# Ternary weights quantised chunk by chunk, with each projection unit scaled in one VectorE operation

## The diff under test

The units are put in the order gate, up, projection of each chunk, and a projection unit now holds the 512 outputs of one chunk (128 hidden features x 512 outputs), so that one factor scales all of it in one operation of 128x512. GpSimd does the last two steps of the first two units in place of four, and takes the second tile's inverse root after them, not between them. The projection's matmuls read 512 contiguous columns in place of four pieces of 128. The number of units, the operations per unit ahead of the scaling and the matmuls stay the same. The host lays the units out in the new order.

```diff
--- before.py
+++ after.py
@@ -36,7 +36,7 @@
 SUB = TT // P
 DC = D // P
 HC = HID // P
-NU = 2 * HC + DC * DC
+NU = 3 * HC
 W_DMAS = 4
 LN_EPS = 1e-5
 RMS_EPS = float(np.finfo(np.float32).eps)
@@ -421,12 +421,10 @@
             sp.dma_start(k[slot * SLOT:slot * SLOT + SROWS, groups], rows[:, groups]).then_inc(self.k_in[part], 16)
 
 
-BLOCK = DC
-BLOCK_UNITS = 3 * BLOCK
 SLOTS_PER_CHUNK = 3
 LEADING = 7
 
-POOL_UNITS = 4
+POOL_UNITS = 2
 SUM_LAG, FACTOR_LAG, SCALE_LAG, DIFF_LAG, COMPARE_LAG, DROP_LAG, SIGN_LAG = 1, 2, 1, 2, 3, 4, 5
 RAW = 4
 MAGS, SCALES, SIGNS = 5, 3, 7
@@ -435,13 +433,12 @@
 
 def gate_up_unit(c, n):
 
-    return c // BLOCK * BLOCK_UNITS + 2 * (c % BLOCK) + n
-
-
-def project_units(c):
-
-    first = c // BLOCK * BLOCK_UNITS + 2 * BLOCK
-    return slice(first, first + DC)
+    return SLOTS_PER_CHUNK * c + n
+
+
+def project_unit(c):
+
+    return SLOTS_PER_CHUNK * c + 2
 
 
 
@@ -449,7 +446,7 @@
 
 
 def is_project(u):
-    return u % BLOCK_UNITS >= 2 * BLOCK
+    return u % SLOTS_PER_CHUNK == 2
 
 
 def first_layer(nc, units, squares, square, neg_half, wt, rows, xn, src, ones, ident, hidden_range, balance, load_weights,
@@ -671,14 +668,11 @@
                                             sgn[:, u % SIGNS, :], ALU.mult).then_inc(wts, 1)
                     return
 
-                for i in range(BLOCK):
-                    c = u // BLOCK_UNITS * BLOCK + i
-                    part = slice(i * P, (i + 1) * P)
-                    dve.wait_ge(hidden_range.sizing, c * hidden_range.STEPS + 5)
-                    last = nc.vector.scalar_tensor_tensor(out=wt[:, u, i, :], in0=kept[:, u % 2, part],
-                                                          scalar=hidden_range.inverse[:, c:c + 1],
-                                                          in1=sgn[:, u % SIGNS, part], op0=ALU.mult, op1=ALU.mult)
-                last.then_inc(wts, 1)
+                c = u // SLOTS_PER_CHUNK
+                dve.wait_ge(hidden_range.sizing, c * hidden_range.STEPS + 5)
+                nc.vector.scalar_tensor_tensor(out=wt[:, u].rearrange("p c n -> p (c n)"), in0=kept[:, u % 2, :],
+                                               scalar=hidden_range.inverse[:, c:c + 1], in1=sgn[:, u % SIGNS, :],
+                                               op0=ALU.mult, op1=ALU.mult).then_inc(wts, 1)
 
             def slot(n):
                 for lag, parts in ((FACTOR_LAG + 2, (3, 4)), (FACTOR_LAG + 1, (2,)), (FACTOR_LAG, (0, 1))):
@@ -846,10 +840,9 @@
 
             nc.gpsimd.memset(v[:, :, :, :, 1], 1.0).then_inc(ones_set, 1)
             pool.wait_ge(consts, 3)
+            pool.wait_ge(veps, 1)
+            inverse_root(rstd[:, 0, :], var_eps[:, 0, :], rstds)
             for u in range(POOL_UNITS):
-                if u < NTILE:
-                    pool.wait_ge(veps, u + 1)
-                    inverse_root(rstd[:, u, :], var_eps[:, u, :], rstds)
                 pool.wait_ge(keeps, u + 1)
                 pool.wait_ge(levels, u + 1)
                 after(pool, wts, u - 1)
@@ -858,6 +851,8 @@
                 pool.wait_ge(kepts, u + 1)
                 nc.gpsimd.tensor_tensor(wt[:, u].rearrange("p c n -> p (c n)"), kept[:, u % 2, :], sgn[:, u % SIGNS, :],
                                         ALU.mult).then_inc(wts, 1)
+            pool.wait_ge(veps, 2)
+            inverse_root(rstd[:, 1, :], var_eps[:, 1, :], rstds)
             for c in range(HC):
                 for t in range(NTILE):
                     r = 2 * c + t
@@ -936,7 +931,7 @@
             def project_part(t, c, s):
                 for part in (h_hi, h_lo):
                     last = nc.tensor.matmul((out0_ps, out1_ps)[t][s][:], part[t][:, place(t, c), s * P:(s + 1) * P],
-                                            wt[:, project_units(c), c % BLOCK, :],
+                                            wt[:, project_unit(c)].rearrange("p c n -> p (c n)"),
                                             start=(c == 0 and part is h_hi),
                                             stop=(c == HC - 1 and part is h_lo))
                 return last
@@ -945,7 +940,7 @@
 
                 if k == 0:
                     pe.wait_ge(hlos, 2 * c + 1)
-                    pe.wait_ge(wts, project_units(c).stop)
+                    pe.wait_ge(wts, project_unit(c) + 1)
                 for s in (2 * k, 2 * k + 1):
                     last = project_part(0, c, s)
                 if k == 1:
@@ -1708,12 +1703,9 @@
 
     a = {name.replace("L0_", ""): np.asarray(value) for name, value in inputs.items()}
 
-    gate_up = a["ffn_w_gate_up"].reshape(2, HC, P, D).transpose(1, 0, 2, 3).reshape(2 * HC, P, D)
-    proj = a["ffn_w_proj"].reshape(DC, P, DC, D).transpose(2, 0, 1, 3).reshape(DC * DC, P, D)
-
-
-    gate_up, proj = gate_up.reshape(DC, 2 * BLOCK, P, D), proj.reshape(DC, DC, P, D)
-    units = np.concatenate([gate_up, proj], axis=1).reshape(NU, P, DC, P).transpose(0, 3, 2, 1).reshape(NU, P, D)
+    gate_up = a["ffn_w_gate_up"].reshape(2, HC, P, DC, P).transpose(1, 0, 4, 3, 2)
+    proj = a["ffn_w_proj"].reshape(DC, P, HC, P).transpose(2, 3, 0, 1)[:, None]
+    units = np.concatenate([gate_up, proj], axis=1).reshape(NU, P, D)
     shared = {
         "units": units,
         "anchor": np.full((2, NG * T), ANCHOR, np.float16),
```

## What the kernel has to compute

```python
def ternary_quant(w_fp32, g=64):
    w = w_fp32.astype(bf16)
    w_g = w.reshape(-1, g)
    scale = clip(mean(abs(w_g), -1, keepdims=True), 1e-8, None)
    q = clip(round(w_g / scale), -1, 1)
    return (q * scale).reshape(w.shape)        # forward value

def ffn(x):                                    # w_gate_up 4096 x 512, w_proj 512 x 2048
    gate, up = split(x @ ternary_quant(w_gate_up).T)
    h = silu(gate) * up
    return rms_norm(h) @ ternary_quant(w_proj).T

x = x + 0.5 * ffn(layernorm(x))
x = x + attention(layernorm(x))                # 32 query heads, 8 key heads, width 16, rotary, softmax over 1024
x = x + 0.5 * ffn(layernorm(x))
```

## Where the time went without the edit

| | before |
|---|---|
| median of three runs | 609.65 us (609.38 to 612.21) |
| profiled execution | 611.75 us, span of its slowest core 609.9 us |
| spans of the eight cores | 597.1 to 609.9 us |
| PE, DVE, ACT, POOL busy | 86%, 69%, 54%, 32% of the span |

### One profiled run, no edit

How to read it: one execution, slowest core, us unless ns; L and a number is a source line. 1 busy time by engine, 2 the same in 40 slices (tenths; PEclk the granted TensorE clock), 3 DMA queues, 4 the chain that set the end, 5 groups by cost and what they waited for, 6 DMA issues and landing times. The chain is left out here.

```text
span 609.9 us, 8729 instructions; the slowest of 8 cores (597.1 to 609.9 us)
## 1 busy us (share of the span) xinstructions
PE 525.4 (86%) x3158; PEld 203.4 (33%) x3158; DVE 417.9 (69%) x686; ACT 326.5 (54%) x599; POOL 193.9 (32%) x173
## 2 busy tenths in 40 slices
PE   1478678788788899997898999999999995999997
PEld 0233233333333345555211222222222232444443
DVE  2999999999999947334259799999999008111112
ACT  4567675677577230112011699998988761333331
POOL 1446445546455442111332300010011003254443
PEclk9899999999999999999655699999999998899999
DMA  7412235123120010001921300000000000000001
GB/s 204 140 37 68 69 104 177 54 70 86 53 52 19 0 35 2 0 27 36 162 59 50 109 31 10 11 20 19 19 2 19 19 18 0 1 0 2 0 2 69
DMA packets 17899, 28.29 MB, mean 46 GB/s; under 512 B 2232, under 2 KB 6712, under 8 KB 17852
## 3 DMA queue, kind: packets, MB, share of 16 engines
q1 hardware_dynamic: 17856, 27.73, 16.6%
HBM read 22.15 MB, written 3.41 MB: 42 GB/s over the span
## 5 line engine op out<-in xcount | busy, mean ns | idle before, releaser
L1571 DVE TENSOR_REDUCE at_neg_max<-at_max_ps 128x1 f32<-128x1024 f32 x128 | 148.2, 1212 | 26.1 <-PE at_max_ps L1371 25.5
L1553 ACT ACTIVATE at_probs<-at_score_ps 128x512 f32<-128x512 f32 x256 | 138.9, 596 | 25.0 <-PE at_score_ps L1387 20.8
L1371 PE MATMUL at_max_ps<-scratch,at_q 48*128 48x512 f16 x256 | 89.2, 435 | 8.4 <-DVE at_neg_max L1571 6.0
L1387 PE MATMUL at_score_ps<-at_q,scratch 50*128 50x512 f16 x256 | 83.3, 397 | 1.2 <-DMA at_q<-at_max_parts 1.2
L1396 PE MATMUL at_out_ps<-at_probs,v 128*32 128x256 f32 x1024 | 82.1, 400 | 0.7 <-ACT at_probs L1553 0.4
L931 PE MATMUL f_up_ps<-late,wt 128*128 128x512 f16 x256 | 60.4, 379 | 13.6 <-DVE scratch L624 13.6
L931 PE MATMUL f_gate_ps<-late,wt 128*128 128x512 f16 x256 | 62.1, 386 | 6.1 <-DVE late L613 3.4
L1108 DVE SCALAR_TENSOR_TENSOR f_h<-f_up_ps,hr_factor,f_gate 128x512 f32<-128x512 f32 x16 | 12.0, 751 | 67.9 <-PE f_up_ps L1161 67.9
L865 POOL TENSOR_TENSOR f_h_lo<-scratch,f_h_hi 128x512 f16<-128x512 f32 x16 | 28.1, 1759 | 54.5 <-ACT f_h_hi L798 54.5
L875 POOL TENSOR_TENSOR scratch<-scratch 128x512 f32<-128x512 f32 x30 | 42.0, 1400 | 0.0
L905 PE MATMUL f_total_ps<-early,f_group 128*128 128x512 bf16 x48 | 19.3, 402 | 25.5 <-ACT early L775 20.4
(11 more groups left out here) (160 smaller groups left out, 872.1 us busy)
## 6 DMA issues: line engine op xcount, KB each, us to landing
early<-units SPq DMA_DIRECT2D x48, 256.0 KB, 2.7
rows<-x SPq DMA_DIRECT2D x2, 1024.0 KB, 11.1
w_qkv<-w_qkv_t SPq DMA_DIRECT2D x1, 1536.0 KB, 6.5
q_rows<-late SPq DMA_DIRECT2D x12, 128.0 KB
at_q<-q_rows SPq DMA_DIRECT2D x8, 192.0 KB, 3.4
scratch<-k_rows SPq DMA_DIRECT2D x2, 672.0 KB, 10.3
late<-w_o_t SPq DMA_DIRECT2D x1, 1024.0 KB, 6.7
late<-at_out SPq DMA_DIRECT2D x8, 128.0 KB, 2.7
```

The source lines that it names most:

```text
L1371: done = nc.tensor.matmul(max_ps[m % 2][:, half * QB:(half + 1) * QB], q[held, n, j // SLOTS, c * P:(c + 1) * P], k[held, n, half * QB:(ha ...
L1387: nc.tensor.matmul(score_bank((n, unit))[:], k[held, n, kc * P:(kc + 1) * P], q[held, n, j // SLOTS, :], start=True, stop=True, tile_posit ...
L1553: nc.scalar.activation(probs[:, kc % PBUF, ORDER[i], :], score_bank((n, unit))[:], ACT.Exp, scale=HD ** -0.5).then_inc(exps, 1)
L1571: nc.vector.tensor_reduce(neg_max[:, n % 2, column:column + 1], max_ps[m % 2][:], AX.X, ALU.max, negate=True).then_inc(maxed, 1)
```

## Timing with the edit

Run time went down by 2.6%.

| | before | after |
|---|---|---|
| median | 610.93 us (4 runs) | 595.15 us (594.29 to 596.42, 4 runs) |
| ratio | | 0.9737, 95% interval 0.9701 to 0.9774 |
| spans of the eight cores, profiled | 597.1 to 609.9 us | 580.0 to 594.3 us |
| first hidden value starts (mean of 8 cores) | 41.9 us | 37.4 us |
| last hidden value starts | 221.9 us | 204.4 us |

A forecast was written before the change was run, and what follows sets the result against it. VectorE was taken to bound the first layer's chunks. Scaling savings less 2 us for two more units left 5 to 27 us; with about a third of the stretch gone, 12 us less gave 598 us, range 587 to 606.

The forecast's parts named there:

- That VectorE sets the pace, with some 37 us before TensorE binds: First-layer chunks, 35 to 217 us: VectorE paces at 11.4 us a chunk, TensorE next at about 9.1, some 37 us away.
- The scalings' own time, 0.45 us a unit and 7 us in all: Projection scalings in the chunks: with stretch wholly kept, 1.13 - 0.68 = 0.45 us gained a unit, 7 us in all.
- the term for the other end of the range: Chunks: 64 small scalings at 659 ns, 42 us, go; 16 wide at 815 ns, 13 us, come; 29 us less.
- A third of the small operations' stretch gone, 7 us: Small scalings in the chunks: much GpSimd stretch moves to VectorE's other operations, about a third really goes; 12 us less overall.
- Two more units for VectorE, 2 us back: Two units move from GpSimd to VectorE: four operations of about 0.5 us, costing 2 us of the gain.
- That the rest only shifts along: Behind 217 us nothing changes, and the earlier end of the first-layer stage should shift the rest along.
- The other side: TensorE waits longer for weights, all stretch stays, and longer low clock in attention eats the rest: about 613 us.

## Afterwards

### Why the prediction was right in its result, and which steps missed

**Main cause.** VectorE bounds the time in which the sixteen chunks of the first layer run, before and after, and the change takes 17.5 us from its way to the last hidden value (221.9 to 204.4 us): 4.4 at the start, 5.1 of the operations' own time, 4.2 of the time in which GpSimd holds VectorE's operations (called stretch below), and 3.7 of idle time, in which VectorE waits for gates from ScalarE. The largest cause is the number of scalings: with the order left as it was and one scaling of 128x512 in place of four of 128x128, the chunks (first to last hidden value) went from 180.0 to 170.0 us. The reverse, the new order with four scalings, took 178.3 us against 167.0.

**That VectorE sets the pace, with some 37 us before TensorE binds: right.** VectorE was busy for 163 of 167 us after. With most of GpSimd's sums of squares left out as well, the chunks fell to 149.7 us, 30 below before, and there VectorE was busy for 144.4 of 150 us and TensorE for 142.9. Nothing was run beyond that, so the 37 itself stays an estimate.

**The scalings' own time, 0.45 us a unit and 7 us in all: right in kind, somewhat large.** It measured 5.1 us from before to after, and 5.0 to 5.5 us in the three pairs of kernels that differ in the number of scalings alone. The wide scaling takes 0.74 us unheld, where 0.68 was put down; in the term for the other end of the range it was put down at 0.82, and it measured 1.64 in the mean of the chunks, since GpSimd's low part holds it nearly every time.

**A third of the small operations' stretch gone, 7 us: the size was a guess, the cause was not known.** The prediction rightly took the small scalings' long times for GpSimd's doing, though the rows it names show no GpSimd operation beside them. The stretch fell by 4.2 us in all, by 5.2 from the number of operations alone in the old order and by 7.3 in the new. The cause is where GpSimd's second operation falls. GpSimd does two operations for each hidden value, the low part and then the sum of squares, and each holds at most one VectorE operation to its end. With four small scalings two are held: 1.24 and 1.35 us where one takes 0.34. With one wide scaling VectorE has reached the next hidden value by the time of the second, and that is not held, 0.74 us as ever. After, 13 of 29 sums of squares run beside a hidden value, and 12 of these hold only 0.14 us of the operation behind it; before, 3 run so. So the sums held VectorE for 17.8 us after, against 26.1. The low parts took 4.0 of this back, 26.6 against 22.6 us. With the sums cut to 16 of 512 columns, four scalings and one had the same stretch, 26.9 us.

**Two more units for VectorE, 2 us back: wrong, and the step that failed.** The four operations did come, for about 1.5 us, but GpSimd's own were dearer. Its second and third unit ran beside the normalisation of the second tile, which took 4.41 us where it takes 1.92, and its fourth held VectorE behind that; ahead of the first hidden value the stretch was 7.3 us before and 2.1 after. Two units fewer for GpSimd are one part of this, and the second tile's inverse root, which no longer keeps its second unit waiting, is the other; they were not run apart. With GpSimd's share and the place of that root changed and nothing else, the first hidden value started 3.7 us earlier, and the chunks behind it took 180.0 us as before. The sign of the term was wrong: what leaves GpSimd was priced only as work that arrives on VectorE, though the prediction had said that GpSimd's operations stretch VectorE's.

**Waits of VectorE for a gate: left out of the sum.** In the old order VectorE waited 1.3 us for a gate in the second chunk of each block of four (chunks 5, 9 and 13, counted from 0, on every core). The even order took these away, and idle time fell by 3.7 us; one scaling in the old order left 8.4 us of it. By itself the order gave little: with four scalings it saved 5 us of idle time and gave nearly 4 back as stretch, since GpSimd operations that had run in VectorE's waits now held something too, 57 of 60 against 51.

**That the rest only shifts along: right.** 17.5 us at the last hidden value stand against 15.8 us in the median time, whose interval of 0.9701 to 0.9774 is 13.8 to 18.3 us. On the cores whose mean granted clock was 0.96 or more the whole span fell by 17.4 us, 598.5 to 581.1.

**The other side,** TensorE waiting longer for its weights with all of the stretch kept, did not come: VectorE's stretch fell, and it remained the bound. What it said of the clock may have come in small: the slowest core, at a lower clock in attention, gained 1.6 us less than the cores at a higher one, which is within the interval. The forecast of 12 us came near partly by luck, since its misses offset each other in part: the start was off by 6 us (4.4 gained, 2 lost forecast) and the idle time by 4 in one direction, the stretch by 3 and the own time by 2 in the other, which leaves 5 between 12 and the 17.5 us at the last hidden value.

The Trainium skill's page "SBUF — State Buffer", section "SBUF: two separate sides", says that VectorE and GpSimd contend for one shared pair of ports as for a lock, which a VectorE operation needs if it runs in a two-port mode or has two inputs in SBUF, and that the loser blocks. The traces agree in who is held: the operations with two SBUF inputs, by up to 1.1 us, and the normalisation, whose mode no trace here shows, but not the hidden value with one input in PSUM, which was stretched by 0.3 us in all in its 31 times.

### What to carry to other kernels

Where GpSimd and VectorE both work from SBUF, read the timeline of both and price an operation on GpSimd by what it holds up on VectorE: here some 0.8 us for each of 60 wide ones, and 17 us of the kernel when 28 of them were cut short. Splitting a VectorE operation into small ones costs more than their own time where GpSimd issues back to back, as there the second GpSimd operation finds one more to hold. Ask for each GpSimd operation which VectorE operation it meets; beside the one here that reads PSUM, it cost 0.14 us in place of about 1.

### What the runs showed of the hardware

A GpSimd operation here holds at most one VectorE operation, and not those that start early in its recorded span: beside the operation recorded from 63.78 to 65.68 us, two of VectorE's with two SBUF inputs, started at 63.91 and 64.25, took their usual 0.42 and 0.41 us, and only the next was held, until 65.82. A scaling of 128x128 then ends 0.15 us behind GpSimd's, one of 128x512 0.55 us behind, in the chunks of every trace and within 0.01, so it seems to begin its real work when GpSimd's is done. The Trainium skill's page "Perfetto Trace Analysis", section "GPSIMD Engine Instruction", warns that a GpSimd span in a profile is unreliable as a duration; this case agrees: two neighbouring low parts of one size after are recorded at 1.96 us (from 100.23) and 1.21 us (from 104.89). With 16 of 512 columns a GpSimd addition is still recorded at 0.59 us in the mean, core 7, against 1.71 for the wide one. These spans are no pure durations either, as with four scalings, core 3, the mean of the same short addition is 0.45:

```profile
L871 POOL TENSOR_TENSOR scratch<-scratch 128x16 f32<-128x16 f32 x27 | 16.0, 592 | 0.0
L871 POOL TENSOR_TENSOR scratch<-scratch 128x512 f32<-128x512 f32 x2 | 3.4, 1712 | 0.0
```
